# Making a guest's key-value product in place in its PSUM bank and scanning it from there

## The chip, the cores and the metric

The kernel runs on one core of one Trainium2 chip. The metric is the device time of one execution in microseconds (us), the median of three runs.

## What is computed

The reference is a hybrid block over four batches of 1024 tokens with 128 features: a selective state-space layer, a feed-forward layer with a mixture of experts, a retention layer followed by attention, and the feed-forward layer again. The change lies in the retention that comes before the attention. Cut to what matters:

```python
g = jnp.exp(-jax.nn.softplus(_lin(x, Wg, bg)))        # one gate for each head and token
def step(M, inp):
    g_t, k_t, v_t, q_t = inp
    M = g_t[..., None, None] * M + k_t[..., None] * v_t[..., None, :]
    h = jnp.einsum('bhd,bhde->bhe', q_t, M)
    return (M, h)
_, hs = jax.lax.scan(step, M0, xs)                    # over the tokens
Q, K = _l2norm(_lin(Hseq, Wq, bq)), _l2norm(_lin(Hseq, Wk, bk))
scores = jnp.einsum('bhqd,bhkd->bhqk', Q, K) * jax.nn.softplus(temp)
```

There are 16 heads of 8 features. The memory `M` of a head is 8 by 8; for each of the 8 value features the kernel makes the product of values and keys for all (head, key feature) pairs on 128 partitions and scans it along the tokens.

## The kernel before, in words

The stage is `attention_and_ffn` (line 1755). Attention itself runs in groups `e` of score tiles, three wide and two wide by turns (`tiles_of`). For each group TensorE makes the scores (`scores`, line 1919) in one of two PSUM buffers, ScalarE takes their exponential (line 2118) into `prob`, and two groups later TensorE multiplies it with the values (`values`, line 1934). TensorE may make the scores of group `e` once the exponential of group `e - 2` has freed their buffer.

While the attention of batch `n - 1` runs, the retention of batch `n` is worked off beside it as a "guest", for n = 1, 2, 3. Constants at the top of the function say after which group of the attention each step of the guest is issued, on every engine alike. All of the guest's results on TensorE go through one PSUM bank, `b_ps` (128 x 512, float32); the rows call it `att_b_ps`. Its 16 units (8 value features for each half of the 1024 tokens) come at the groups

```python
UNITS = 2 * HD
UNIT_AT = tuple(31 + 5 * w // 2 for w in range(10)) + (57, 59, 63, 65, 69, 71)
SUM_AT = (55, 75)
PROJECT_QK_AT = (61, 67, 77, 79)
```

A unit `w` is: `key_value` on TensorE makes the values into `b_ps` by three matmuls (line 1968); `outer` on VectorE adds a bias, multiplies by the keys and writes the product to SBUF, `kv_sb[:, w % 2, :]` (line 2219); `scan` on VectorE scans the product into `mem` (line 2230); `weigh` on GpSimd multiplies `mem` with the queries (line 1881). In the rows `kv_sb` has the name of the buffer that it shares, `att_z_tok`.

What keeps `b_ps` safe is semaphores. The next `key_value` waits for `kv_done` of the unit before it, that is, until `outer` has read the bank. The same wait on `kv_done` stands ahead of two other users of the bank that come after a unit: `add_heads` (the sum over heads, line 2007) and the first two `project_qk` (line 2021). TensorE's instructions are issued in program order, so whatever follows a waiting matmul, scores and values included, is issued behind it. At most places scores of a group and one or two `values` stand between a unit and the next user of the bank.

Of the kernel before, what the change touches and what calls it, by code (L numbers as in the profile page):

```python
# [27 lines left out]
P = 128  # L28
B, T = 4, 1024
HALF = 512  # L30
HALVES = (slice(0, HALF), slice(HALF, T))
# [1723 lines left out]
def attention_and_ffn(t):  # L1755
# [34 lines left out]
    def guest(e):  # L1790
        n = max(i for i in range(B) if OPENING[i] <= e)
        return (n + 1, e - OPENING[n]) if n + 1 < B else (None, None)
# [18 lines left out]
    with Stage(nc, "att") as q:  # L1811
# [4 lines left out]
        att = den  # L1816
        stats, mv = q.sb("stats", [P, 2, NT, 6]), q.sb("mv", [P, 2, NT, 2])
        veps, rstd = q.sb("veps", [P, 2, NT]), q.sb("rstd", [P, 2, NT])
        z_tok = kv_sb = q.sb("z_tok", [P, 2, HALF])
        with Stage(nc, "guest") as a:  # L1820
            z_hi, z_lo = a.sb("z_hi", [P, T], F16), a.sb("z_lo", [P, T], F16)
            k_sb, q_sb, g_sb = (a.sb(n, [P, T]) for n in ("k_sb", "q_sb", "g_sb"))
            mem, qm = a.sb("mem", [P, HD, HALF]), a.sb("qm", [P, HD, HALF])
# [3 lines left out]
        b_ps = q.ps("b_ps", [P, HALF])  # L1827
# [25 lines left out]
        v_made, kv_done, scanned, weighed = (q.count(n, UNITS) for n in ("v_made", "kv_done", "scanned", "weighed"))  # L1853
# [7 lines left out]
        with nc.Block() as block:  # L1861
# [46 lines left out]
            def _(pe):  # L1908
# [57 lines left out]
                def parts(out, w_hi, w_lo, x_hi, x_lo):  # L1966
                    for i, (w, x) in enumerate(((w_hi, x_hi), (w_hi, x_lo), (w_lo, x_hi))):
                        last = pe.matmul(out, w, x, start=i == 0, stop=i == 2)  # L1968
                    return last
# [18 lines left out]
                def key_value(n, w):  # L1988
                    h, m = divmod(w, HD)
                    if w == 0:  # L1990
                        pe.wait_ge(copied.sem, copied.at(n - 1, 7))
                    else:
                        pe.wait_ge(kv_done.sem, kv_done.at(n - 1, w - 1))
                    if w == 10:
                        pe.wait_ge(h_copied.sem, h_copied.at(n - 1, 0))
                    if w in (12, 14):
                        pe.wait_ge(raw_done.sem, raw_done.at(n - 1, w // 2 - 6))
                    i = len(RET_MATS) + m
                    parts(b_ps[:, :], t.ret_hi[:, i, :], t.ret_lo[:, i, :], z_hi[:, HALVES[h]],
                          z_lo[:, HALVES[h]]).then_inc(v_made.sem, 1)  # L2000

                def add_heads(n, h):
                    pe.wait_ge(weighed.sem, weighed.at(n - 1, HD * h + HD - 1))
                    pe.wait_ge(kv_done.sem, kv_done.at(n - 1, (9, 15)[h]))
                    for odd in range(2):
                        for c in range(4):
                            last = pe.matmul(b_ps[32 * c:32 * c + 32, :], t.head_sum[:, odd, :], qm[:, 4 * odd + c, :],
                                             start=not odd, stop=bool(odd))
                    last.then_inc(summed.sem, 1)

                def project_qk(n, i):
                    half, x = divmod(i, 2)
                    if i < 2:
                        pe.wait_ge(kv_done.sem, kv_done.at(n - 1, (11, 13)[i]))
                    elif i == 2:
                        pe.wait_ge(h_copied.sem, h_copied.at(n - 1, 1))
                    else:
                        pe.wait_ge(raw_done.sem, raw_done.at(n - 1, 2))
                    for j in range(NT):
                        at = half * HALF + j * P  # L2020
                        last = pe.matmul(b_ps[:, j * P:(j + 1) * P], t.h_seq[:, 0, at:at + P], t.qk_mats[:, x, :],
                                         start=True, stop=True)
                    last.then_inc(qk_made.sem, 1)
# [9 lines left out]
                def entertain(n, x):  # L2033
                    if x in TURN_X_AT:
                        turn_x(n, TURN_X_AT.index(x))
                    if x in TURN_Z_AT:
                        turn_z(n, TURN_Z_AT.index(x))
                    if x in MAKE_AT:
                        make(n, MAKE_AT.index(x))
                    if x in UNIT_AT:  # L2040
                        key_value(n, UNIT_AT.index(x))
                    if x in SUM_AT:
                        add_heads(n, SUM_AT.index(x))
                    if x in PROJECT_QK_AT:
                        project_qk(n, PROJECT_QK_AT.index(x))
                    if x in TURN_QK_AT:
                        turn_qk(n, TURN_QK_AT.index(x))

                done = 0
                for e in range(GROUPS + BEHIND):  # L2050
# [9 lines left out]
                    if e < GROUPS:  # L2060
                        n, x = guest(e)
# [18 lines left out]
                for u in range(net.LAG, B * net.M + net.LAG):  # L2080
                    b, m = divmod(u, net.M)
# [54 lines left out]
            def _(dve):  # L2136
# [79 lines left out]
                def outer(n, w):  # L2216
                    h, m = divmod(w, HD)
                    dve.wait_ge(v_made.sem, v_made.at(n - 1, w))
                    dve.scalar_tensor_tensor(kv_sb[:, w % 2, :], b_ps[:, :], t.bsv_large[:, m:m + 1], k_sb[:, HALVES[h]],  # L2219
                                             ALU.add, ALU.mult).then_inc(kv_done.sem, 1)  # L2220

                def scan(n, w):
                    h, m = divmod(w, HD)
                    if m == 0:
                        dve.wait_ge(opened.sem, opened.at(n - 1, h))
                    dve.wait_ge(kv_done.sem, kv_done.at(n - 1, w))
                    if h:
                        dve.wait_ge(scanned.sem, scanned.at(n - 1, w - HD))
                        dve.wait_ge(weighed.sem, weighed.at(n - 1, w - HD))
                    dve.tensor_tensor_scan(mem[:, m, :], g_sb[:, HALVES[h]], kv_sb[:, w % 2, :],  # L2230
                                           mem[:, m, HALF - 1:HALF] if h else 0.0, ALU.mult,
                                           ALU.add).then_inc(scanned.sem, 1)

# [44 lines left out]
                def entertain(n, x):  # L2278
                    if x in TURN_X_AT:
                        statistics(n, TURN_X_AT.index(x))  # L2280
                    if x in NORMAL_AT:
                        normalise(n, NORMAL_AT.index(x))
                    if x in TURN_Z_AT:
                        take_z(n, TURN_Z_AT.index(x))
                    if x in MAKE_AT:
                        take(n, MAKE_AT.index(x))
                    if x in OPEN_AT:
                        open_gate(n, OPEN_AT.index(x))
                    if x in UNIT_AT:
                        outer(n, UNIT_AT.index(x))  # L2290
                        scan(n, UNIT_AT.index(x))
                    if x in SUM_AT:
                        take_sum(n, SUM_AT.index(x))
                    if x in PROJECT_QK_AT:
                        add_bias(n, PROJECT_QK_AT.index(x))
                    if x in REDUCE_AT:
                        reduce(n, REDUCE_AT.index(x))
                    if x == RECIPROCAL_AT:
                        reciprocals(n)
                    for i in range(4):  # L2300
                        if x == SCALE_AT[i]:
                            make_unit(n, i)
                    if x in TURN_QK_AT:
                        take_qk(n, TURN_QK_AT.index(x))
# [3 lines left out]
                for e in range(GROUPS):  # L2308
# [12 lines left out]
                    n, x = guest(e)  # L2321
# [19 lines left out]
                for u in range(B * net.M + net.LAG):  # L2341
                    b, m = divmod(u - net.LAG, net.M)
# [112 lines left out]
def hybrid_layer(nc, dram):  # L2455
    t = Layer(nc, dram)
    batches = list(range(B))
    with Stage(nc, "all") as whole:
        constant_buffers(t, whole)
        with Stage(nc, "ssm") as ssm:  # L2460
            scan_buffers(t, ssm, ssm, ssm)
            before_the_scan(t)
            selective_scan(t, batches)
        ffn(t, "ffn1", batches)
        with Stage(nc, "hv") as hv:
            t.v_tok = hv.sb("v_tok", [P, 2, TT, P])
            t.part = hv.sb("part", [P, 2, 2, 2, T], F16)
            t.h_seq = hv.sb("h_seq", [P, 1, T])
            retention(t, batches[:1])
            queries_and_keys(t, batches[:1])  # L2470
            attention_and_ffn(t)
        store(t)
# [65 lines left out]
```

## Time and profile before

| | us |
|---|---|
| median of 3 runs | 1251.87 |
| lowest and highest run | 1250.12, 1252.2 |
| the profiled execution, its own time | 1251.51 |
| the span of its trace | 1249.6 |
| TensorE busy (pipelined, ends modelled) | 1063.0 |
| ScalarE busy | 945.1 |
| VectorE busy | 793.6 |
| GpSimd busy | 355.3 |

The busy times cover the whole program, of which the stage of the change is about half; the attention runs from about 548 us of the span on. PE is TensorE's matmuls, PEld its weight loads, DVE VectorE, ACT ScalarE, POOL GpSimd.

### The profile page before, as it was taken

The page shows a single profiled execution, that of the slowest core. Times are in us where ns is not written, and L with a number is a line of the kernel's source. Part 1 is how long each engine was busy: PE and PEld are TensorE (multiplying, and loading weights), DVE is VectorE, ACT ScalarE, POOL GpSimd, SP SyncE. Part 2 cuts the span into 40 slices and gives each one's busy share as a digit, 9 for nine tenths or more (in the row PEclk, how much of TensorE's full clock was granted, in tenths as well). Part 3 has the DMA queues.
Part 4 walks back from the last instruction along what each step waited for, and adds up shares of the span by engine and source line. Part 5 has one row for each costly group of instructions (what it writes and reads, how often), then busy time and mean ns, then how long its engine had stood idle before and what let it go on. Part 6 is the DMA issues. An engine that isn't in the chain of part 4 may idle for free. (4 is left out here: it accounts for less than half of the span.)

```text
span 1249.6 us, 16058 instructions
## 1 busy us (share of the span) xinstructions
PE 1063.0 (85%) x5850; PEld 377.5 (30%) x5850; DVE 793.6 (64%) x1158; ACT 945.1 (76%) x901; POOL 355.3 (28%) x243
## 2 busy tenths in 40 slices
PE   6667778777699995549998999899998899899996
PEld 3223333333344442132222222222222222134443
DVE  6789998998476755643664556536654543276654
ACT  7786575655488882039988998888988999987884
POOL 5139886867011212400330013200330000001110
PEclk9969998999799996769998999999998999999998
DMA  3001010110100000010110111010110111101112
GB/s 118 1 17 68 34 34 34 51 48 4 35 32 20 20 32 1 1 34 1 26 27 9 43 27 26 10 24 20 27 27 13 39 26 26 48 5 35 35 34 67
DMA packets 24207, 36.72 MB, mean 29 GB/s; under 512 B 7362, under 2 KB 11970, under 8 KB 24130
## 3 DMA queue, kind: packets, MB, share of 16 engines
q1 hardware_dynamic: 24130, 35.71, 10.5%
q8 instruction: 46, 0.75, 0.3%
q14 instruction: 31, 0.25, 0.1%
HBM read 16.82 MB, written 6.29 MB: 18 GB/s over the span
## 5 line engine op out<-in xcount | busy, mean ns | idle before, releaser
L2118 ACT ACTIVATE att_prob<-score_s_ps 128x1536 f32<-128x1536 f32 (+1 forms) x410 | 477.8, 1240 | 57.2 <-PE score_s_ps L1919 54.6
L1934 PE MATMUL score_o_ps<-att_prob,att_va 128*32 128x512 f32 x2048 | 279.3, 618 | 0.0
L1919 PE MATMUL score_s_ps<-att_q_st,att_k_st 32*128 32x512 f16 x1024 | 156.7, 393 | 42.4 <-ACT att_prob L2118 30.5
L770 POOL TENSOR_TENSOR scan_hc<-scan_state,scan_c_rep 128x1024 f32<-128x1024 f32 x64 | 152.2, 2396 | 67.8 <-DVE scan_state L714 67.6
L714 DVE TENSOR_TENSOR_SCAN scan_state<-scan_decay,scan_drive_ps 128x1024 f32<-128x1024 f32 x64 | 142.8, 2270 | 0.0
L149 PE MATMUL scan_y_ps<-scan_hc,all_ident 128*128 128x512 f32 x256 | 127.1, 621 | 11.4 <-DVE scan_y_sb L733 6.5
L690 ACT ACTIVATE scan_c_rep<-scan_c_ps 128x1024 f32<-128x1024 f32 x64 | 65.4, 1021 | 81.2 <-PE scan_c_ps L149 81.1
L1881 POOL TENSOR_TENSOR guest_qm<-guest_mem,guest_q_sb 128x512 f32<-128x512 f32 x48 | 61.2, 1277 | 189.8 <-DVE guest_mem L2230 170.9
L1919 PEld LDWEIGHTS score_s_ps<-att_q_st,att_k_st 32*128 32x128 f16 x1024 | 37.3, 91 | 254.6 <-ACT att_prob L2118 188.8
L707 DVE TENSOR_TENSOR scan_drive_ps<-scan_drive_ps,ssm_du_t 128x1024 f32<-128x1024 f32 x64 | 77.7, 1220 | 10.4 <-PE scan_drive_ps L149 10.3
L159 PE MATMUL ffn_o_ps<-ffn_hid_hi,ffn_w_sel 128*128 128x512 f16 x256 | 75.9, 379 | 2.2 <-DVE ffn_hid_lo L1345 1.1
L149 PE MATMUL scan_drive_ps<-ssm_bc,ssm_sel 96*128 96x512 bf16 x128 | 41.3, 406 | 42.0 <-DVE scan_state L714 35.3
L686 ACT ACTIVATE scan_decay<-ssm_dt_t,all_a_neg 128x1024 f32<-128x1024 f32 x64 | 72.9, 1140 | 0.0
L149 PEld LDWEIGHTS scan_y_ps<-scan_hc,all_ident 128*128 128x128 f32 x256 | 49.9, 197 | 57.2 <-issue 38.9
L2219 DVE SCALAR_TENSOR_TENSOR att_z_tok<-att_b_ps,all_bsv_large,guest_k_sb 128x512 f32<-128x512 f32 x48 | 36.0, 750 | 48.5 <-PE att_b_ps L1968 48.5
L1345 DVE SCALAR_TENSOR_TENSOR ffn_hid_lo<-ffn_hid,ffn_share,ffn_hid_hi 128x1024 f16<-128x1024 f32 x32 | 41.1, 1284 | 33.1 <-ACT ffn_hid_hi L1328 33.1
L1934 PEld LDWEIGHTS score_o_ps<-att_prob,att_va 128*32 128x32 f32 x2048 | 40.6, 109 | 66.7 <-issue 61.7
L1093 DVE SCALAR_TENSOR_TENSOR ffn_hid_lo<-ffn_hid,ffn_share,ffn_hid_hi 128x1024 f16<-128x1024 f32 x32 | 41.0, 1283 | 24.6 <-ACT ffn_hid_hi L1002 24.4
L1291 POOL TENSOR_TENSOR all_x_t<-all_x_t,ffn_y 128x1024 f32<-128x1024 f32 x4 | 12.0, 3006 | 150.0 <-DVE ffn_y L1353 150.0
L149 PE MATMUL scan_c_ps<-ssm_bc,ssm_sel 96*128 96x512 bf16 x128 | 40.8, 402 | 3.3 <-DVE all_x_t L737 2.6
L998 ACT ACTIVATE ffn_hid<-ffn_h_ps,ffn_be 128x1024 f32<-128x1024 f32 x32 | 35.5, 1110 | 10.0 <-PE ffn_h_ps L159 9.4
L1324 ACT ACTIVATE ffn_hid<-ffn_h_ps,ffn_be 128x1024 f32<-128x1024 f32 x32 | 35.6, 1112 | 9.5 <-PE ffn_h_ps L159 7.6
(320 smaller groups left out, 1697.9 us busy)
## 6 DMA issues: line engine op xcount, KB each, us to landing
ffn_w_sel<-w_split SPq DMA_DIRECT2D x16, 512.0 KB, 3.2
w_split<-scan_w_parts SPq DMA_DIRECT2D x8, 512.0 KB, 2.9
att_q_st<-hv_part SPq DMA_DIRECT2D x64, 64.0 KB, 2.1
att_k_st<-hv_part SPq DMA_DIRECT2D x64, 64.0 KB, 2.1
pre_x_half<-in_x SPq DMA_DIRECT2D x8, 256.0 KB, 4.3
scan_w_raw<-in_w1e SPq DMA_DIRECT2D x8, 256.0 KB, 3.3
scan_w_raw<-in_w2e SPq DMA_DIRECT2D x8, 256.0 KB, 3.6
out<-store_out SPq DMA_DIRECT2D x8, 256.0 KB, 2.4
```

What stands on the lines that cost most here:

```text
L149: last = pe.matmul(out[:, h], w, rhs[:, h], start=start, stop=stop)
L159: last = pe.matmul(out[:, h], w, x[:, h], start=start and i == 0, stop=stop and i == len(parts) - 1)
L686: act.activation(decay[:, n % 4, :], t.dt_t[batches[b]][:, :], ACT.Exp, scale=t.a_neg[:, n:n + 1]).then_inc(decayed.sem, 1)
L690: act.activation(c_rep[:, n % 4, :], c_ps[:, :], ACT.Copy).then_inc(c_copied.sem, 1)
L707: dve.tensor_tensor(drive_ps[n % 2][:, :], drive_ps[n % 2][:, :], t.du_t[batches[b + n // NS]][:, :], ALU.mult).then_inc(driven.sem, 1)
L714: dve.tensor_tensor_scan(state[:, (b * NS + k) % 3, :], decay[:, k % 4, :], drive_ps[k % 2][:, :], 0.0, ALU.mult, ALU.add).then_inc(scanne ...
L770: pool.tensor_tensor(hc[:, n % 4, :], state[:, k % 3, :], c_rep[:, n % 4, :], ALU.mult).then_inc(weighed.sem, 1)
L1345: dve.scalar_tensor_tensor(self.hid_lo[:, m % 3, :], self.hid[:, m % 2, :], self.factor(b, m // FC), self.hid_hi[:, m % 3, :], ALU.mult, A ...
L1881: pool.tensor_tensor(qm[:, m, :], mem[:, m, :], q_sb[:, HALVES[h]], ALU.mult).then_inc(weighed.sem, 1)
L1919: last = pe.matmul(s_ps[e % 2][:, k, :], k_st[rows, g % 2, kc * P:(kc + 1) * P], q_st[rows, g % 2, HALVES[half]], start=True, stop=True)
L1934: last = pe.matmul(o_ps[half][32 * j:32 * j + 32, :], va[:, g % 2, kc, j, :], prob[:, (GH * v + j) % RING, :], start=kc == 0, stop=kc == K ...
L2118: act.activation(prob[:, first % RING:first % RING + k, :], s_ps[e % 2][:, 0:k, :], ACT.Exp).then_inc(exped.sem, 1)
```

## The change

`outer` writes its product back to `b_ps`, over the values, and `scan` reads it from there. The buffer `kv_sb` goes. Since the bank is now in use until the scan has read it, the three waits on `kv_done` ahead of later users of the bank become waits on `scanned`. `scan` still waits for `kv_done`.

```diff
-        z_tok = kv_sb = q.sb("z_tok", [P, 2, HALF])
+        z_tok = q.sb("z_tok", [P, 2, HALF])
...
 def key_value(n, w):
-                        pe.wait_ge(kv_done.sem, kv_done.at(n - 1, w - 1))
+                        pe.wait_ge(scanned.sem, scanned.at(n - 1, w - 1))
...
 def add_heads(n, h):
                     pe.wait_ge(weighed.sem, weighed.at(n - 1, HD * h + HD - 1))
-                    pe.wait_ge(kv_done.sem, kv_done.at(n - 1, (9, 15)[h]))
+                    pe.wait_ge(scanned.sem, scanned.at(n - 1, (9, 15)[h]))
...
 def project_qk(n, i):
                     if i < 2:
-                        pe.wait_ge(kv_done.sem, kv_done.at(n - 1, (11, 13)[i]))
+                        pe.wait_ge(scanned.sem, scanned.at(n - 1, (11, 13)[i]))
...
 def outer(n, w):
-                    dve.scalar_tensor_tensor(kv_sb[:, w % 2, :], b_ps[:, :], t.bsv_large[:, m:m + 1], k_sb[:, HALVES[h]],
+                    dve.scalar_tensor_tensor(b_ps[:, :], b_ps[:, :], t.bsv_large[:, m:m + 1], k_sb[:, HALVES[h]],
                                              ALU.add, ALU.mult).then_inc(kv_done.sem, 1)
...
 def scan(n, w):
-                    dve.tensor_tensor_scan(mem[:, m, :], g_sb[:, HALVES[h]], kv_sb[:, w % 2, :],
+                    dve.tensor_tensor_scan(mem[:, m, :], g_sb[:, HALVES[h]], b_ps[:, :],
                                            mem[:, m, HALF - 1:HALF] if h else 0.0, ALU.mult,
                                            ALU.add).then_inc(scanned.sem, 1)
```

## Rows read from the trace of the kernel before

**Rows 1.** The page, part 1: busy time, share of the span and instructions of each engine.

```profile
PE 1063.0 (85%) x5850; PEld 377.5 (30%) x5850; DVE 793.6 (64%) x1158; ACT 945.1 (76%) x901; POOL 355.3 (28%) x243
```

**Rows 2.** Busy time in the three stretches of the units; columns in the first line.

```profile
core 0: us, PE busy (x) PEld busy (x) DVE busy (x) ACT busy (x) POOL busy (x), PEclk, DMA share, GB/s
597.00:656.00 59.00, 58.16 (x424) 14.38 (x424) 37.98 (x43) 52.53 (x45) 22.38 (x18) 1.00 0.14 28
...
sum 177.00, PE 174.36 PEld 42.79 DVE 112.73 ACT 157.86 POOL 67.27; mean PE 58.12 PEld 14.26 DVE 37.58 ACT 52.62 POOL 22.42
```

**Rows 3.** Waits of ScalarE from 597 to 656 us: total us, times, longest us.

```profile
ACT att_prob L2118 <- PE score_s_ps L1919: 6.4, 11, 1.1
```

**Rows 4.** Lines 2219 and 2230: shortest, median, longest (ns), first and last start (us).

```profile
L2219 DVE SCALAR_TENSOR_TENSOR att_z_tok<-att_b_ps,all_bsv_large,guest_k_sb x48: 740/751/752, 598.3 to 929.9; 128x512 f32<-128x512 f32 x48
...
L2230 DVE TENSOR_TENSOR_SCAN guest_mem<-guest_g_sb,att_z_tok x24: 1224/1224/1383, 599.2 to 899.3; 128x512 f32<-128x512 f32 x24
L2230 DVE TENSOR_TENSOR_SCAN guest_mem<-guest_g_sb,guest_mem,att_z_tok x24: 1283/1284/1450, 625.1 to 930.7; 128x512 f32<-128x512 f32 x24
```

**Rows 5.** Timeline, a short turn of the first guest: start us, us, engine, line, operation.

```profile
604.99 0.39 PE L1968 MATMUL att_b_ps<-guest_z_hi,all_ret_hi 128*128 128x512 f16 x1
...
605.85 0.75 DVE L2219 SCALAR_TENSOR_TENSOR att_z_tok<-att_b_ps,all_bsv_large,guest_k_sb 128x512 f32<-128x512 f32 x1 [2.01 <-PE att_b_ps L1968]
...
606.27 1.06 PE L1934 MATMUL score_o_ps<-att_prob,att_va 128*32 128x512 f32 x8
606.63 1.22 DVE L2230 TENSOR_TENSOR_SCAN guest_mem<-guest_g_sb,att_z_tok 128x512 f32<-128x512 f32 x1
...
607.27 0.39 PE L1968 MATMUL att_b_ps<-guest_z_hi,all_ret_hi 128*128 128x512 f16 x1
...
608.02 0.39 PE L1919 MATMUL score_s_ps<-att_q_st,att_k_st 32*128 32x512 f16 x2
...
608.59 0.39 PE L1919 MATMUL score_s_ps<-att_q_st,att_k_st 32*128 32x512 f16 x3 [0.18 <-ACT att_prob L2118]
...
608.91 1.06 PE L1934 MATMUL score_o_ps<-att_prob,att_va 128*32 128x512 f32 x8
```

**Rows 6.** Timeline, the same step of TensorE from scores to values without a wait.

```profile
611.98 0.60 PE L1919 MATMUL score_s_ps<-att_q_st,att_k_st 32*128 32x512 f16 x5
...
612.51 1.07 PE L1934 MATMUL score_o_ps<-att_prob,att_va 128*32 128x512 f32 x8
```

**Rows 7.** Timeline of TensorE: other short distances between users of the bank.

```profile
623.41 0.39 PE L1968 MATMUL att_b_ps<-guest_z_hi,all_ret_hi 128*128 128x512 f16 x1
...
625.80 0.39 PE L1968 MATMUL att_b_ps<-guest_z_hi,all_ret_hi 128*128 128x512 f16 x1
...
628.19 1.92 PE L2007 MATMUL att_b_ps<-guest_qm,all_head_sum 128*32 128x512 f32 x16
...
744.93 0.39 PE L1968 MATMUL att_b_ps<-guest_z_hi,all_ret_hi 128*128 128x512 f16 x1
...
747.53 0.39 PE L1968 MATMUL att_b_ps<-guest_z_hi,all_ret_hi 128*128 128x512 f16 x1
```

**Rows 8.** VectorE by line and shape: busy us, mean ns, idle before it.

```profile
L1565 DVE TENSOR_TENSOR_SCAN ret_mem<-ret_g_sb,ret_kv_ps 128x1024 f32<-128x1024 f32 x8 | 17.8, 2269 | 0.0
...
L1557 DVE SCALAR_TENSOR_TENSOR ret_kv_ps<-ret_kv_ps,all_bsv_large,ret_k_sb 128x1024 f32<-128x1024 f32 x8 | 10.3, 1290 | 10.0 <-PE ret_kv_ps L159 10.0
...
L463 DVE SCALAR_TENSOR_TENSOR pre_y<-pre_x,all_vec,pre_y 128x1024 f32<-128x1024 f32 x4 | 5.1, 1286 | 0.1
```

**Rows 9.** Timeline of an earlier stage: scans out of PSUM, and matmuls waiting for them.

```profile
501.79 4.45 DVE L1565 TENSOR_TENSOR_SCAN ret_mem<-ret_g_sb,ret_kv_ps 128x1024 f32<-128x1024 f32 x2
...
506.30 0.60 PE L159 MATMUL ret_kv_ps<-ret_z_hi,all_ret_hi 128*128 128x512 f16 x2 [0.71 <-DVE ret_mem L1565]
...
511.34 1.03 PE L159 MATMUL ret_kv_ps<-ret_z_hi,all_ret_hi 128*128 128x512 f16 x2 [3.57 <-DVE ret_mem L1565]
```

**Rows 10.** A stretch of the attention with a low clock; columns as in rows 2.

```profile
672.00:677.00 5.00, 4.03 (x20) 0.63 (x24) 2.84 (x6) 4.15 (x5) 0.00 (x0) 0.50 0.01 3
```

## The prediction

> **What bounds the kernel now.** I read the page first, then the stretches in which the units run, then the waits there, then the timeline of single turns. Over the whole program no engine is full: TensorE has 85% and ScalarE 76% [rows 1]. That average mixes stages, so I looked at the 59 us in which each of the three guests works off its 16 units. There TensorE is busy 174.36 of 177 us, ScalarE 157.86 and VectorE 112.73, at a granted clock of 1.00, 2.4 GHz [rows 2]. A busy TensorE can be pipelining, so the second sign counts more: what ScalarE, the next fullest, waits for. In the first guest's stretch it waits 6.4 us in 11 places, all for scores from TensorE [rows 3]; it is fed late and isn't the one that holds. The third sign is the pace of TensorE. Its blocks follow one another at fixed distances: a `key_value` takes 0.75 us until the scores behind it (607.27 to 608.02) [rows 5], scores of two groups 0.53 (611.98 to 612.51) [rows 6], `values` 1.00 until the next block (606.27 to 607.27) [rows 5]. I looked down the timeline of the three stretches for larger distances, and found only some 1.4 us a guest, where TensorE waits for an exponential. So in these stretches TensorE bounds, with next to nothing in hand, and VectorE, which the change works on, has a third of its time free.
>
> **What the change removes.** The name of a buffer in SBUF, whose space `z_tok` keeps: 0 us. No instruction goes or comes. The two halves of the buffer let VectorE write the next product while the last is scanned, but VectorE does the two in order itself, so nothing was gained by them and nothing is lost.
>
> **The two instructions that move to PSUM.** `outer` takes 751 ns; `scan` takes 1224 ns in the first half of the tokens and 1284 ns in the second, up to 1450 in single cases [rows 4]. Neither has been seen in its new form at this size, but an earlier stage does just the same with 1024 columns: the product in place in PSUM takes 1290 ns, where the same operation between SBUF operands takes 1286, and the scan out of PSUM takes 2269 ns [rows 8]. For `outer` I take no change. For `scan` the bounds are half of 2269, 1135 ns, if there were no fixed part in it, and the 1450 ns of the slowest scan now. Nearest is the scan of the same size, so I take 1224 and 1284 ns again: 1024 columns at 2269 fit a cost for each column of about (2269 - 1224) / 512 = 2.04 ns with the same fixed part, whether the product lies in SBUF or PSUM.
>
> One rule speaks against this. The Trainium skill, Perfetto Trace Analysis, section Optimizing Scalar/DVE Operations, gives VectorE about 60 ns for an access to SBUF and about 125 ns to PSUM. As an estimate from that page, each scan would take 65 ns longer, and the sum below would be 1.7 us larger. The 4 ns between the two products [rows 8] don't show it, and I leave it out of the sum.
>
> **The wait that is added.** This is the whole of the change in time. Now TensorE's next user of the bank must wait for `outer`; then it must wait for `scan`. From the start of a `key_value`, one turn goes: 0.86 us until `outer` starts (604.99 to 605.85), 0.78 until `scan` starts (to 606.63), then the scan, 1.22 [rows 5]. Then the matmul is let go, 0.06 us after the end of the scan, as in the earlier stage (501.79 + 4.45 = 506.24, the matmul at 506.30) [rows 9]. That makes 0.86 + 0.78 + 1.22 + 0.06 = 2.92 us in the first half, and with 1.28 for the scan 2.98 in the second. Before, it was 0.86 + 0.75 + 0.06 = 1.67 us, and every next user came later than that anyway.
>
> Now compare with when the next user comes. Of the 48 units I took the distance from the start of `key_value` to the start of the next matmul into the bank. In 22 it is 3.39 us or more, beyond 2.98: these cost nothing, because the attention's own blocks fill the time. In 26 it is shorter: 9 times 2.28 (604.99 to 607.27) [rows 5], 14 times 2.39 (623.41 to 625.80, or to the sum over heads, 625.80 to 628.19), and three others from 2.17 to 2.60 (744.93 to 747.53) [rows 7]. All are sums of TensorE's blocks, as 0.75 + 0.53 + 1.00 = 2.28, so they will come again. Of the 26, 10 are in the first half and 16 in the second. Required: 10 x 2.92 + 16 x 2.98 = 76.9 us. There: 9 x 2.28 + 14 x 2.39 + (2.60 + 2.60 + 2.17) = 61.35. TensorE will stand still for 76.9 - 61.35 = 15.5 us, 0.6 at each place.
>
> Behind the waiting matmul on TensorE's queue stand the scores of the next group and the `values`; behind the scores ScalarE waits with its exponentials. On VectorE nothing is queued ahead of what it does now. GpSimd's `weigh` follows the scan at an unchanged distance and stays hidden. The sync engine's transfers follow the attention's blocks and move with them.
>
> **What is absorbed.** Where TensorE waits for an exponential that ScalarE had begun before the new wait, part of the delay is not a loss. After 607.27 this is so: scores to values take 0.89 (608.02 to 608.91), with a wait for ScalarE marked [rows 5], against 0.53 without one [rows 6], so 0.36 us. I find four such places behind a short distance, two of 0.36 and two of 0.25: 1.2 us in all. The other waits follow exponentials that will be late themselves. Nothing later gives time back: after the units each engine goes on in the order of the same groups.
>
> **The sum.** 15.5 - 1.2 = 14.3 us. Against the profiled execution's 1251.51 us that is 1265.8; its own time is 0.36 under the median, less than the runs differ. I say 1266.
>
> **Rivals.**
>
> *The wait is half hidden (7%).* With two score buffers ScalarE may hold an exponential in hand during each stall, and TensorE then catches up. For it: ScalarE has about a group's work ahead at some places. Against: after it TensorE would have to run faster than its blocks allow, and ScalarE is already starved 6.4 us a stretch [rows 3]. If half of the 14.3 came back: 1258.7.
>
> *No change (4%).* The scan would have to end before TensorE comes. At a distance of 2.28 this leaves 2.28 - 0.86 - 0.78 - 0.06 = 0.58 us for it, and no scan row, even halved, is under 1.13 [rows 8]. Or TensorE's apparent pace hides slack. Then 1252. That the change doesn't hold TensorE at all, because the wait is not where the diff puts it, belongs here.
>
> *Faster (3%).* If VectorE were what holds the stretch, its scans out of PSUM could shorten it: 48 x (1.25 - 1.135) = 5.5 us, to 1246. It decides once VectorE has no idle time in the stretch. It has 59 - 38 = 21 us [rows 2].
>
> *The clock falls (6%).* TensorE now stands still 26 times. In the earlier stage a standstill of 0.71 us was followed by a pair of matmuls in 0.60 us, the clock's upper level, and one of 3.57 us by a pair in 1.03, the lower [rows 9]; a low stretch in the attention ran 5 us at 0.50, 1.2 GHz [rows 10], in which half of 5 us is lost. My stalls are of 0.6 us, near the first of these. If every third led to such a stretch, 9 x 2.5 = 22 us would come on top: 1288. The Trainium skill, TensorE: Matmul & The Clock Gate, section A second HAM failure mode: psum-queue depth-cycling, tells of just this, short idle times between groups of matmuls with the clock going back and forth. The 0.60 us after 0.71 us of standstill speaks against it here.
>
> **How the numbers follow.** The forecast, TensorE held about 0.6 us at 26 places with little given back, has 80%. Its own bounds: a scan of 1135 ns takes 26 x 0.11 = 2.9 us off, and twice the absorption another 1.2, so 1261.7; scans all as slow as 1.40, as a few are now, add 26 x 0.14 = 3.6, no absorption 1.2, so 1270.6. The range must take some of the half-hidden case and some of what I can't see in TensorE's queue: 1258 to 1274. The measurement can tell about 0.2%, 2.5 us, from no change. Faster by more than that: 3%. Within: 5%, the no-change case and a little of the half-hidden one. Slower: 92%.
>
> **What would show it.** Right: the line of matmuls into the bank shows waits for `guest_mem` of line 2230, some 26, about 15 us in all; distances of 2.28 and 2.39 become 2.92 to 2.98, and those over 3.3 stay; ScalarE's wait for scores grows by a similar sum; each 59 us stretch becomes some 64 us; the clock there stays at 1.00; the rest of the program is as long as before. The scan reads 1.2 to 1.3 us. Wrong: the distances grow but the stretches don't (TensorE had slack), the scan is far from 1.25, or the clock in the stretches is under 1.00.

## The result and the profile after

The changed kernel takes 1266.45 us (median of four runs, 1266.27 to 1268.61) against 1250.99 us of the kernel before beside it. The ratio is 1.0127, with a 95% interval from 1.011 to 1.0145, so the loss is 15.5 us (13.8 to 18.1). The profiled execution took 1266.34 us, 14.83 us more than that of before.

First the two instructions that now work in PSUM, in the view of single lines (shortest, median and longest in ns, first and last start in us):

```profile
L2219 DVE SCALAR_TENSOR_TENSOR att_b_ps<-att_b_ps,all_bsv_large,guest_k_sb x48: 758/759/760, 599.1 to 946.0; 128x512 f32<-128x512 f32 x48
...
L2230 DVE TENSOR_TENSOR_SCAN guest_mem<-guest_g_sb,att_b_ps x24: 1220/1221/1222, 599.9 to 912.2; 128x512 f32<-128x512 f32 x24
L2230 DVE TENSOR_TENSOR_SCAN guest_mem<-guest_g_sb,guest_mem,att_b_ps x24: 1279/1280/1281, 627.5 to 946.8; 128x512 f32<-128x512 f32 x24
```

Beside [rows 4], the product is 8 ns longer and the scan 3 to 4 ns shorter; together they changed nothing to speak of. What is gone are the scans of up to 1450 ns: all 24 of a kind now lie within 2 ns. The loss is not in VectorE's work.

Next the waits of TensorE from 590 to 960 us (total us, times, longest us):

```profile
PE score_s_ps L1919 <- ACT att_prob L2118: 14.3, 23, 3.7
PE att_b_ps L1968 <- DVE guest_mem L2230: 10.1, 19, 0.7
PE att_b_ps L2021 <- DVE guest_mem L2230: 2.3, 4, 0.6
PE att_b_ps L2007 <- DVE guest_mem L2230: 2.0, 3, 0.7
```

The first row is not new: in the matching part of the kernel before, from 590 to 944 us, TensorE waits 14.8 us for exponentials. The lower three are new: TensorE waits for scans 19 + 4 + 3 = 26 times, 14.4 us in all. One of them, in the timeline, is the turn of [rows 5]:

```profile
605.74 0.39 PE L1968 MATMUL att_b_ps<-guest_z_hi,all_ret_hi 128*128 128x512 f16 x1
...
606.60 0.76 DVE L2219 SCALAR_TENSOR_TENSOR att_b_ps<-att_b_ps,all_bsv_large,guest_k_sb 128x512 f32<-128x512 f32 x1 [2.00 <-PE att_b_ps L1968]
...
607.02 1.07 PE L1934 MATMUL score_o_ps<-att_prob,att_va 128*32 128x512 f32 x8
607.39 1.22 DVE L2230 TENSOR_TENSOR_SCAN guest_mem<-guest_g_sb,att_b_ps 128x512 f32<-128x512 f32 x1
608.66 0.10 PEld L1968 LDWEIGHTS att_b_ps<-guest_z_hi,all_ret_hi 128*128 128x128 f16 x1 [1.49 <-DVE guest_mem L2230]
608.67 0.39 PE L1968 MATMUL att_b_ps<-guest_z_hi,all_ret_hi 128*128 128x512 f16 x1 [0.58 <-DVE guest_mem L2230]
...
609.42 0.60 PE L1919 MATMUL score_s_ps<-att_q_st,att_k_st 32*128 32x512 f16 x5
...
609.85 2.37 ACT L2118 ACTIVATE att_prob<-score_s_ps 128x1024 f32<-128x1024 f32 x2 [0.57 <-PE score_s_ps L1919]
```

The values end at 607.02 + 1.07 = 608.09 and the next unit starts at 608.67, 0.06 us after the end of the scan. The distance between the two units is 2.93 us where it was 2.28. The last two rows show what is queued behind: the scores come 0.75 us after the held unit, and ScalarE stands still for 0.57 us before its next exponential. TensorE's standstill reads 0.58 us although the distance grew by 0.65: in [rows 5] the next unit starts at 607.27, 0.06 us before the values end (606.27 + 1.06 = 607.33), so part of the delay falls in time in which TensorE is still busy.

The three stretches of the units; columns as in [rows 2]. These windows are wider than the delay asks for and hold 28 matmuls more than those before (1294 against 1266). From the start of a guest's first unit to its second sum over heads, the three stretches grew by 5.55, 4.34 and 4.95 us, 14.84 in all:

```profile
597.00:663.00 66.00, 60.05 (x436) 14.74 (x436) 38.50 (x45) 54.30 (x47) 22.39 (x18) 1.00 0.12 25
742.00:806.00 64.00, 59.01 (x428) 14.49 (x428) 37.44 (x41) 53.14 (x46) 22.45 (x18) 1.00 0.12 26
886.00:951.00 65.00, 59.82 (x430) 14.37 (x426) 37.42 (x41) 53.82 (x46) 22.44 (x18) 1.00 0.12 25
sum 195.00, PE 178.88 PEld 43.61 DVE 113.37 ACT 161.26 POOL 67.27; mean PE 59.63 PEld 14.54 DVE 37.79 ACT 53.75 POOL 22.42
```

TensorE was busy 174.36 of 177 us [rows 2] and is busy 178.88 of 195 now: its share has gone from 99% to 92%. The clock stayed at 1.00. And ScalarE's waits in the first stretch, 6.4 us in 11 places before [rows 3]:

```profile
ACT att_prob L2118 <- PE score_s_ps L1919: 11.8, 18, 1.8
```

In the other two stretches these waits went from 6.3 and 5.8 to 10.6 and 11.0 us; over all three they grew by 14.9 us.

The profiled difference of 14.83 us looks like the 14.84 of the stretches, but that is chance. The changed kernel's trace is 0.75 us late already at its first unit, another 0.6 us is lost between the first and the second guest, and 1.3 us come back behind the last unit. At both places the kernel before already has a short time at the lower clock after a wait for an exponential (3.70 and 2.70 us), [rows 10] among them; in the changed kernel it ends later at the first place (granted clock 0.50 over the block of values shown, 0.64 before) and earlier at the second (0.77, 0.50 before). At the second a wait for a transfer of keys is shorter as well. Before, then after:

```profile
676.34 1.58 PE L1934 MATMUL score_o_ps<-att_prob,att_va 128*32 128x512 f32 x8
...
955.02 1.94 PE L1934 MATMUL score_o_ps<-att_prob,att_va 128*32 128x512 f32 x8
...
974.28 0.39 PE L1919 MATMUL score_s_ps<-att_q_st,att_k_st 32*128 32x512 f16 x2 [1.05 <-DMA att_k_st<-hv_part]
```

```profile
682.64 1.94 PE L1934 MATMUL score_o_ps<-att_prob,att_va 128*32 128x512 f32 x8
...
971.14 1.33 PE L1934 MATMUL score_o_ps<-att_prob,att_va 128*32 128x512 f32 x8
...
988.91 0.39 PE L1919 MATMUL score_s_ps<-att_q_st,att_k_st 32*128 32x512 f16 x2 [0.36 <-DMA att_k_st<-hv_part]
```

From the first unit to TensorE's last matmul the trace is 14.0 us longer.

### The profile page after: what moved, and what is told of

It reads as the page before. It is cut to its first block and busy times, and to the rows that moved or that the text cites. A ratio compares the mean times of both kernels' runs of the same rounds, so it can differ in the third digit from the quotient of the medians.

```text
span 1264.5 us, 16058 instructions
## 1 busy us (share of the span) xinstructions
PE 1066.3 (84%) x5850; PEld 380.2 (30%) x5850; DVE 793.4 (63%) x1158; ACT 945.6 (75%) x901; POOL 355.6 (28%) x243
## 5 line engine op out<-in xcount | busy, mean ns | idle before, releaser
L707 DVE TENSOR_TENSOR scan_drive_ps<-scan_drive_ps,ssm_du_t 128x1024 f32<-128x1024 f32 x64 | 77.7, 1220 | 10.4 <-PE scan_drive_ps L149 10.2
L2219 DVE SCALAR_TENSOR_TENSOR att_b_ps<-att_b_ps,all_bsv_large,guest_k_sb 128x512 f32<-128x512 f32 x48 | 36.4, 759 | 57.8 <-PE att_b_ps L1968 57.8
L998 ACT ACTIVATE ffn_hid<-ffn_h_ps,ffn_be 128x1024 f32<-128x1024 f32 x32 | 35.5, 1110 | 10.1 <-PE ffn_h_ps L159 9.4
```

Source lines behind the costliest of these rows:

```text
L707: dve.tensor_tensor(drive_ps[n % 2][:, :], drive_ps[n % 2][:, :], t.du_t[batches[b + n // NS]][:, :], ALU.mult).then_inc(driven.sem, 1)
```

## The experiments

Line numbers are those of each run's own kernel; where lines were added they are a few higher, and `guest_mem` is always the scan.

**The wait alone.** The product stays in SBUF; only the three waits change.

```diff
-                        pe.wait_ge(kv_done.sem, kv_done.at(n - 1, w - 1))
+                        pe.wait_ge(scanned.sem, scanned.at(n - 1, w - 1))
...
-                    pe.wait_ge(kv_done.sem, kv_done.at(n - 1, (9, 15)[h]))
+                    pe.wait_ge(scanned.sem, scanned.at(n - 1, (9, 15)[h]))
...
-                        pe.wait_ge(kv_done.sem, kv_done.at(n - 1, (11, 13)[i]))
+                        pe.wait_ge(scanned.sem, scanned.at(n - 1, (11, 13)[i]))
```

> The product stays in its buffer in SBUF; only the three waits ahead of the bank's next users go from the end of the product to the end of the scan. Theory (the longer hold of the bank is the whole cost): 26 stalls of TensorE, 15 us, so 1266 us like the changed kernel, and TensorE's waits for the scans in the trace as in it. Rival (the operands in PSUM cost something): under 1262. Beside it: the scans of 1.37 to 1.45 us that the kernel before shows are gone here too if they come from GpSimd working at the same time, and are still here if they come from the product lying in SBUF.

Measured: 1268.49 us, ratio to the kernel before 1.0114 (1.0088 to 1.014), the same loss as the change. TensorE's waits, in the same view as above:

```profile
PE att_b_ps L1968 <- DVE guest_mem L2230: 10.0, 19, 0.7
PE att_b_ps L2021 <- DVE guest_mem L2230: 2.3, 4, 0.6
PE att_b_ps L2007 <- DVE guest_mem L2230: 2.0, 3, 0.7
```

They are the waits of the changed kernel to 0.1 us. From the first unit to TensorE's last matmul this trace is 13.9 us longer than that of before, against 14.0 in the changed kernel. The memory in which the product lies has no part in the loss that these figures show. The long scans are gone here too, with the product in SBUF, so at this point their cause looked to be GpSimd's timing.

**In place only where the next user comes late.** Which units these are was read off the distances in the trace of before; the other 26 are listed. The three waits and the scan's input follow the same condition.

```diff
+    SHORT = {1: (2, 4, 6, 8, 9, 10, 11, 13, 14), 2: (0, 3, 6, 8, 9, 11, 12, 14), 3: (0, 2, 4, 7, 9, 10, 12, 13, 14)}
+    def in_bank(n, w):
+        return w not in SHORT[n]
...
+                        free = scanned if in_bank(n, w - 1) else kv_done
+                        pe.wait_ge(free.sem, free.at(n - 1, w - 1))
...
+                    dve.scalar_tensor_tensor(b_ps[:, :] if in_bank(n, w) else kv_sb[:, w % 2, :], b_ps[:, :], t.bsv_large[:, m:m + 1], k_sb[:, HALVES[h]],
```

> In place and with the longer wait only for the 22 units whose next user of the bank comes 3.39 us or later; the other 26 as before. Theory (only a distance under 2.92 to 2.99 us costs): no stall, 1251 us within 0.2% of the kernel before. Rival (each unit in place costs the same): 22 of 48 parts of 15 us, 7 us, so 1258.

Measured: 1251.85 us, ratio 0.999 (0.9976 to 1.0003): no change. No wait for a scan is left on TensorE. So a hold of 2.9 us that ends before the next user comes is free, and this version keeps the loss out, though it frees no memory.

**In place only where the next user comes early.** The same edit with the condition turned round.

```diff
-        return w not in SHORT[n]
+        return w in SHORT[n]
```

> In place and with the longer wait only for the 26 units whose next user comes 2.17 to 2.60 us after; the other 22 as before. Theory: the whole loss, 15 us, so 1266. Rival (each unit costs the same): 26 of 48 parts, 8 us, so 1259.

Measured: 1267.25 us, ratio 1.0109 (1.0083 to 1.0135): the loss of the changed kernel within the interval. The two runs together place it: the 26 units carry it, and the 22 carry none that the interval of the run before (-0.24% to 0.03%) shows.

**Only the seven ahead of a sum or a projection.** The edit against the run before this one:

```diff
-        return w in SHORT[n]
+        return w in SHORT[n] and w in (9, 11, 13)
```

> In place and with the longer wait only for the 7 units that stand a short distance ahead of a sum over heads or a projection; the other 41 as before. Theory (the loss adds up place by place, as the waits in the trace do): the changed kernel's trace has 4.3 us of such waits at 7 places, so 1255.5 us, 0.35% over the kernel before. Rival (single waits are made up for by what the engines have in hand, and only many in a row cost): 1251 within 0.1%.

Measured: 1257.77 us, ratio 1.0046 (1.0026 to 1.0066), so 3.3 to 8.3 us for 7 places; the trace has 4.5 us of waits there, and the seven distances grew by 5.1. Single stalls are not made up for, and the size fits a loss that adds up place by place. It doesn't decide whether a place costs just its wait or somewhat more.

**A longer wait.** A unit of the changed kernel waits for GpSimd as well, but for units 0 and 9 of each guest.

```diff
                         pe.wait_ge(scanned.sem, scanned.at(n - 1, w - 1))
+                    if w and w != 9:
+                        pe.wait_ge(weighed.sem, weighed.at(n - 1, w - 1))
```

> The changed kernel with a still longer wait: a unit's matmuls (but for unit 0 and unit 9 of each guest) also wait until GpSimd has weighed the unit before. A turn then takes 0.86 + 0.79 + 1.22 + 0.08 + 1.27 + 0.06 = 4.28 us in the first half and 4.34 in the second. Against the distances of the kernel before that is 48 us of standstill at 42 places, where the change has 16 at 26. Theory (TensorE bounds, a stall is lost in full but for 1 to 3 us): 1251 + 46 = 1297. Rival (half of a stall is hidden by the exponentials in hand): 1275. Rival (longer stalls bring the clock down): over 1305 with a granted clock under 1.00 in the stretches of the units.

Measured: 1313.82 us, ratio 1.0475 (1.0447 to 1.0502), 60 us over the kernel before and more than the 46 of the theory. The third case came in. The timeline of TensorE around such a wait, and three windows (columns as in [rows 2]):

```profile
761.01 0.38 PE L1968 MATMUL att_b_ps<-guest_z_hi,all_ret_hi 128*128 128x512 f16 x1 [1.97 <-POOL guest_qm L1881]
...
762.07 1.94 PE L1934 MATMUL score_o_ps<-att_prob,att_va 128*32 128x512 f32 x8
763.94 0.61 PE L1919 MATMUL score_s_ps<-att_q_st,att_k_st 32*128 32x512 f16 x2
764.48 1.54 PE L1934 MATMUL score_o_ps<-att_prob,att_va 128*32 128x512 f32 x8
765.95 0.39 PE L1919 MATMUL score_s_ps<-att_q_st,att_k_st 32*128 32x512 f16 x3
```

```profile
622.04:627.21 5.17, 5.17 (x27) 0.82 (x28) 1.98 (x2) 2.55 (x3) 1.27 (x1) 0.67 0.00 0
627.21:631.57 4.36, 2.53 (x20) 0.59 (x17) 1.98 (x2) 3.55 (x3) 1.26 (x1) 1.00 0.00 0
917.00:937.00 20.00, 16.13 (x92) 3.06 (x88) 7.91 (x8) 12.97 (x12) 5.06 (x4) 0.83 0.19 39
```

A block of values that takes 1.06 us elsewhere takes 1.94 at 762.07, after a standstill of 1.97 us, and the granted clock of the 20 us from 917 on is 0.83, where the changed kernel has 1.00. I compared each distance with the longer of two: its own in the kernel before, and the turn. The turns came out at 4.36 and 4.42 us, 0.08 longer than I had put them, which makes 51 us in place of 48. Eight distances are longer still, by 0.76 to 1.57 us, 8.2 us in all. In these eight the granted clock is 0.65 to 0.75, as from 622.04 to 627.21, and in the other 40 it is 0.96 to 1.00, as in the one behind. That is 59 of the 60 us. Stalls of up to 2.1 us are lost in full like short ones, and at eight places the clock fell as well.

**Units behind the next scores.** 15 units that follow another by a short distance are put off on TensorE by one block.

```diff
+    LATER = {1: (3, 5, 7, 15), 2: (1, 4, 7, 13, 15), 3: (1, 3, 5, 8, 11, 15)}
...
                     if x in UNIT_AT:
-                        key_value(n, UNIT_AT.index(x))
+                        if UNIT_AT.index(x) in LATER[n]:
+                            put_off.append((n, UNIT_AT.index(x)))
+                        else:
+                            key_value(n, UNIT_AT.index(x))
...
                         scores(e)
+                    if put_off:
+                        key_value(*put_off.pop())
```

> The changed kernel with TensorE's order altered: 15 of the units that come a short distance after another are issued behind the scores of the next group. These distances grow by 0.32 us of TensorE's work, from 2.28 or 2.39 to 2.60 or 2.71; 11 short ones stay. Theory (a stall is the turn less the distance): 15 x 0.32 = 4.8 us less than the changed kernel, 1261.6. Rival (each wait costs a fixed amount, or the wait is not what counts): 1266.

Measured: 1263.65 us, ratio 1.0097 (1.0071 to 1.0122). Less than the changed kernel, but its interval overlaps with that one's. The trace is clearer:

```profile
PE att_b_ps L1970 <- DVE guest_mem L2239: 3.2, 7, 0.7
PE att_b_ps L2023 <- DVE guest_mem L2239: 2.3, 4, 0.6
PE att_b_ps L2009 <- DVE guest_mem L2239: 2.0, 3, 0.7
```

Of the 26 waits for scans 14 are left, 7.5 us in place of 14.4. More vanished than 15 x 0.32 us; the time didn't follow as far. The next run says why.

**The same order without the change.** The kernel before, with those 15 units put off.

> The kernel before, with its buffer in SBUF and its short wait, and the same 15 units issued behind the scores of the next group. No stall was there, so theory: 1251 within 0.2%. Rival (the order alone feeds ScalarE better, and that is what the re-ordered changed kernel gains from): 3 to 5 us faster, 1247.

Measured: 1255.12 us, ratio 1.0025 (1.0011 to 1.004), 3 us slower. The rival is out. The theory's 0.2% lies inside the interval, but no cost at all lies outside it: the order costs something by itself. Its trace has distances of 2.96 and 3.02 us already with the short wait, where 2.60 of TensorE's work was reckoned: the unit now stands behind scores that wait for an exponential. So part of the wait for the scan was traded for a wait for ScalarE. Fifteen distances grew by 10.1 us in all and fifteen behind them shrank by 6.6, which leaves 3.5; TensorE's waits for exponentials from 590 to 985 us went from 20.1 to 23.0 us. Between these two runs of one order the hold of the bank costs 1263.65 - 1255.12 = 8.5 us, and the distances differ by 8.1, against 15 in the order of before.

**Units amid the values.** Of the 15 units, 13 are issued between the second and the third head of the next group's values; at the other two no block follows.

```diff
                     for j in range(GH):
+                        if j == GH // 2 and put_off:
+                            key_value(*put_off.pop())
                         last = pe.matmul(o_ps[half][32 * j:32 * j + 32, :], va[:, g % 2, kc, j, :],
```

> As the run before it, but the 15 units are issued amid the values of the next group, behind two of the four heads: distances grow by 0.32 + 0.50 to 3.1 or 3.2 us, over the turn of 2.92 to 2.99, and the following distances of 3.6 shrink to 2.8. Theory: 15 x 0.6 = 9 us less than the changed kernel and some 1.5 us more at the followers, about 1259. Rival: 1266 as before.

Measured: 1276.66 us, ratio 1.0197 (1.0172 to 1.0222). A miss by some 18 us, to the wrong side of both. The timeline of TensorE at one such place:

```profile
617.21 1.05 PE L1938 MATMUL score_o_ps<-att_prob,att_va 128*32 128x512 f32 x4
618.20 0.39 PE L1972 MATMUL att_b_ps<-guest_z_hi,all_ret_hi 128*128 128x512 f16 x1
...
618.95 1.05 PE L1938 MATMUL score_o_ps<-att_prob,att_va 128*32 128x512 f32 x4
619.93 0.60 PE L1921 MATMUL score_s_ps<-att_q_st,att_k_st 32*128 32x512 f16 x5
620.46 1.06 PE L1938 MATMUL score_o_ps<-att_prob,att_va 128*32 128x512 f32 x8
621.46 0.39 PE L1972 MATMUL att_b_ps<-guest_z_hi,all_ret_hi 128*128 128x512 f16 x1
```

Two heads (x4, 617.21 to 618.20) take 0.99 us until the next block, and the four heads of an uncut block (x8, 620.46 to 621.46) take 1.00. I had taken half a block to be half as long.

**The same order without the change.**

> The kernel before, product in SBUF and short wait, with 15 units issued amid the values of the next group, as in the run in place that came out at 1277 us. In that run's trace 13 blocks of values are cut in two, and each half of two heads takes 0.99 us where a whole block of four takes 1.00. Theory (a cut block costs a second 1 us, whatever the bank does): 13 us over the kernel before and some 2 to 3 us for the altered order, so 1266. Rival (the cut costs only together with the hold of the bank): 1251 to 1255.

Measured: 1269.18 us, ratio 1.0133 (1.0104 to 1.0161), about 17 us (13 to 20) over the kernel before, with the product in SBUF and the short wait, as the theory has it. So cut and order cost this without the hold of the bank. The hold adds 1276.66 - 1269.18 = 7.5 us, where the run in place has 7.3 us of waits for scans.

## Why the prediction was right

The sign and the size came out as forecast: 1266.45 us against 1266, well inside the range. That the two differ by only 0.45 us is in part luck, since the kernel before beside it took 1250.99 us and the forecast started from 1251.51. The loss to compare with the forecast's 14.3 is 15.5 us (13.8 to 18.1).

- *TensorE bounds the stretches of the units.* Shown: a stall of TensorE there reaches the end, for a few places, for 26, and for the longer wait.
- *The two instructions in PSUM.* Taken at no change; 8 ns more and 3 to 4 ns less. By an estimate from the Trainium skill (Perfetto Trace Analysis, Optimizing Scalar/DVE Operations) a scan would have become 65 ns longer; here a scan of 512 columns out of PSUM takes 1221 ns against 1224 out of SBUF, so the measurement decides against it for these operations.
- *The turn.* 2.92 and 2.98 us forecast, 2.93 and 2.99 measured; the first unit of a half and the sum over heads take longer, 3.00 to 3.08, which I had not told apart. The 26 distances grew by 16.3 us in the trace, against 15.5 forecast. This term was under-sized by 0.8 us.
- *The places.* 26 short and 22 long, by the trace; the two runs that part them bear it out.
- *Absorption.* 1.2 us forecast, 1.5 us measured as the sum by which the 22 long distances shrank, in five places where I had seen four. Together 16.3 - 1.5 = 14.8 us, against 14.3.
- *Nothing later gives time back.* This step missed: 1.3 us came back between 955 and 975 us of the kernel before, behind the last unit, in the changed kernel and in the one with the wait alone alike. The 0.6 us between the first two guests, which both have too, were not in the sum either. Both are outside the units, and most of them is where a time at the lower clock ends. With them the trace is 14.0 us longer from the first unit on, close to 14.3 because these errors and the 0.8 us of the turn nearly cancel.
- *The rivals.* Half hidden: not so, ScalarE's waits grew by 14.9 us in the three stretches. Faster: VectorE's scans hardly moved. The clock: at 1.00 in all three stretches of the changed kernel, so 26 stalls of 0.5 to 0.7 us left it alone in this kernel. The Trainium skill (TensorE: Matmul & The Clock Gate, A second HAM failure mode: psum-queue depth-cycling) tells of a clock going back and forth between bursts; the run with standstills of up to 2.1 us shows it, with eight distances at 0.65 to 0.75 among others at 1.00, and the changed kernel doesn't.

What stays open is why the order with later units costs 3 us by itself: the distances account for 3.5 us and the waits for exponentials grew by 2.9, but no run takes these waits away.

## What to carry to other kernels

Before a buffer is given up so that the producer's bank serves as one, write down two times: how long the bank will now be held, from the start of its writer to the end of its last reader, and how soon the next user comes by the work of its own queue. Here the cost was the sum of the shortfalls on TensorE, the engine that bounds, and a hold that ended in time was free. Whoever fills a wait by putting other work there must look at what that work ran together with.

## What the runs showed of the hardware that was not expected

**Matmuls with 32 output partitions ran together, and only when issued together.** Four heads of values take 1.00 us in one block, two heads 0.99. In the block from 620.46 on, the first matmuls of the four heads start within 0.02 us; in a cut block those of the last two heads start only behind the unit, 1.7 us after the first two. Thirteen blocks were cut, and the kernel with the product in SBUF got about 17 us slower by that, order included.

**A scan slows beside GpSimd when its product lies in SBUF, and doesn't when it lies in PSUM.** The run that is in place only ahead of late users has the timing of before, with GpSimd's products overlapping 15 scans by up to 0.36 us, and scans of both kinds (shortest, median, longest ns):

```profile
L2238 DVE TENSOR_TENSOR_SCAN guest_mem<-guest_g_sb,guest_mem,att_z_tok x16: 1283/1284/1441, 624.0 to 926.9; 128x512 f32<-128x512 f32 x16
L2238 DVE TENSOR_TENSOR_SCAN guest_mem<-guest_g_sb,att_b_ps x14: 1220/1220/1221, 598.1 to 894.7; 128x512 f32<-128x512 f32 x14
```

In the kernel before, the eight scans that overlap with GpSimd by 0.19 us or more take 47 to 166 ns longer than their kind. Here seven scans out of PSUM overlap by 0.18 to 0.29 us, six of the first half and one of the second, and they take 1220 and 1280 ns, as those that overlap with nothing; the one out of SBUF that overlaps by 0.36 us takes 1441. The run with the seven places is the counterpart. That same scan comes out of PSUM there, overlaps by 0.35 us and takes 1280, while seven out of SBUF overlap by 0.19 to 0.30 us and take 47 to 161 ns longer:

```profile
L2238 DVE TENSOR_TENSOR_SCAN guest_mem<-guest_g_sb,att_z_tok x24: 1224/1224/1385, 599.8 to 903.8; 128x512 f32<-128x512 f32 x24
...
L2238 DVE TENSOR_TENSOR_SCAN guest_mem<-guest_g_sb,guest_mem,att_b_ps x7: 1279/1280/1280, 628.1 to 927.6; 128x512 f32<-128x512 f32 x7
```

In the changed kernel and in the one with the wait alone no scan overlaps with GpSimd at all, which is why the long ones were gone there whatever the memory.
